# DLRM tower on one core: one transpose group earlier, ScalarE's moves and loads reordered, the last grams moved bank by bank, half of a table signalled

## The edit

It has five parts. Table 1's rest, computed by VectorE in two halves, is signalled after the first half too, and the first product with table 1 waits for that half alone. The last transpose group of tile 2 goes between the two halves of layer 2 of tile 0. ScalarE moves its first group of tile 3 ahead of its loads for tile 2, and issues three of these loads (columns 2 to 0) where it issued four; SyncE issues six where it issued five. The grams of tile 3 are moved in four pieces, one for each bank, where three were used. At the end ScalarE moves the first half of the turned pairs and VectorE the second (it was the other way round), and the last dense product of layer 1 goes behind the turning transposes.

```diff
--- before.py
+++ after.py
@@ -54,7 +54,7 @@
 
 
 BOTH = [t < LAST for t in range(TILES)]
-PIECES = [[(q, q + 1) for q in range(QUADS)] if BOTH[t] else [(0, 2), (2, 3), (3, 4)] for t in range(TILES)]
+PIECES = [[(q, q + 1) for q in range(QUADS)] for t in range(TILES)]
 PIECES_READY = [sum(len(p) for p in PIECES[:t]) for t in range(TILES + 1)]
 
 MOVED = [sum(len(p) // (1 + both) for p, both in zip(PIECES[:t], BOTH)) for t in range(TILES + 1)]
@@ -62,7 +62,7 @@
 J = 3
 NI = SLOTS // J
 
-BY_SP = range(4, NI)
+BY_SP = range(3, NI)
 
 
 HEIGHTS = [2, 5, 8, 11, 14, 18, 20, 24, 26]
@@ -163,6 +163,7 @@
         gram_cleared = sem("gram_cleared")
         hi_ready = sem("hi_ready")
         lo_ready = sem("lo_ready")
+        half_ready = sem("half_ready")
         distance_ready = sem("distance_ready")
         hot_dve_ready, hot_act_ready = sem("hot_dve_ready"), sem("hot_act_ready")
         hot_dve_used, hot_act_used = sem("hot_dve_used"), sem("hot_act_used")
@@ -363,7 +364,10 @@
                                            start=(c == 0), stop=False)
                             continue
                         begin = 0 if k > 0 else CHUNKS[0] // 2
-                        if c == begin:
+                        if k == 1 and c == 0:
+
+                            pe.wait_ge(half_ready, 1)
+                        if c == (begin if k != 1 else CHUNKS[0] // 2):
 
                             pe.wait_ge(lo_ready, SPLITS.index(k) + 1)
                         cols = slice((c - begin) * DIM, (c - begin + 1) * DIM)
@@ -513,8 +517,8 @@
             layer_1(0, True)
             turn_groups(2, range(2, GROUPS[2] - 1))
             layer_2(0, 0)
+            turn_groups(2, range(GROUPS[2] - 1, GROUPS[2]))
             layer_2(0, 1)
-            turn_groups(2, range(GROUPS[2] - 1, GROUPS[2]))
 
             grams(2)
             layer_1(1, True)
@@ -533,9 +537,10 @@
             grams(3)
             layer_3(0, LAST)
             fold()
-            for n in range(C1):
+            for n in range(C1 - 1):
                 layer_1_dense(3, n)
             turn_pairs()
+            layer_1_dense(3, C1 - 1)
             layer_1(3, False)
             for half in range(2):
                 for m in range(C2):
@@ -611,6 +616,8 @@
                                          table_hi[(k - 1) % TABLE_RING].bitcast(F32)[:, cols], ALU.subtract)
                 if part == parts - 1:
                     rest.then_inc(lo_ready, 1)
+                elif k == 1:
+                    rest.then_inc(half_ready, 1)
 
             def unit_and_tables(u, a, b):
 
@@ -652,8 +659,8 @@
                                 ).then_inc(y_done, 1)
 
             def move_zt():
-                dve.wait_ge(zt_ready, 1)
-                dve.tensor_copy(zt[LAST % 2][:, 0:2, :, :], bank_a[0:PLACES, 2, 0:2 * J * R]).then_inc(zt_dve, 1)
+                dve.wait_ge(zt_ready, 2)
+                dve.tensor_copy(zt[LAST % 2][:, 2:4, :, :], bank_a[0:PLACES, 3, 0:2 * J * R]).then_inc(zt_dve, 1)
 
             def some_pairs():
                 dve.wait_ge(fold_ready, 1)
@@ -789,8 +796,8 @@
                 act.activation(h2[:, 1, t, :], layer_2_bank(t, 1), ACT.Relu, bias=b2_sb[:, 1:2]).then_inc(h2_act, 1)
 
             def move_zt():
-                act.wait_ge(zt_ready, 2)
-                act.copy(zt[LAST % 2][:, 2:4, :, :], bank_a[0:PLACES, 3, 0:2 * J * R]).then_inc(zt_act, 1)
+                act.wait_ge(zt_ready, 1)
+                act.copy(zt[LAST % 2][:, 0:2, :, :], bank_a[0:PLACES, 2, 0:2 * J * R]).then_inc(zt_act, 1)
 
             def other_pairs():
                 act.wait_ge(fold_ready, 2)
@@ -853,8 +860,8 @@
             move_both(act, copy, gram_act, 2, (1, 3))
             store_grams(act, 2, (2, 3))
             move_h1(1)
+            move_groups(act, copy, xt_act, 3, range(0, 1))
             load_pairs(act, 2, reversed(range(BY_SP[0])))
-            move_groups(act, copy, xt_act, 3, range(0, 1))
             move_h2(1)
             move_groups(act, copy, xt_act, 3, range(1, 3))
             move_h1(2)
```

## The computation

```python
# 512 samples, 26 embedding tables with rows of 128 floats, r_dense_x is [512, 128]
e = jnp.stack([tbl_0[ids[:, 0]], ..., tbl_25[ids[:, 25]]], axis=1)
combined = jnp.concatenate([e, r_dense_x[:, None, :]], axis=1)        # [512, 27, 128]
interact = jnp.einsum('bfd,bgd->bfg', combined, combined)
z = interact[:, _TRIU_I, _TRIU_J]                                     # pairs above the diagonal
h = jnp.concatenate([z, r_dense_x], axis=1)
h = jnp.maximum(h @ W_top1 + b_top1, 0.0)                             # 479 -> 512
h = jnp.maximum(h @ W_top2 + b_top2, 0.0)                             # 512 -> 256
y = h @ W_top3                                                        # 256 -> 1
```

## Where the time went without the edit

| | |
|---|---|
| times of three executions | 102.11, 103.33, 102.02 us; median 102.11 us |
| profiled execution | 103.21 us, its span 101.4 us, granted clock 1.0 |
| TensorE (PE) busy | 95.7 us, 94% of the span, 1007 matmuls |
| VectorE (DVE), ScalarE (ACT), GpSimd (POOL) busy | 63.6, 52.3, 60.6 us |
| chain that ended last | PE 80%, DMA 7%, DVE 6%, ACT 2%, ACT's queue 2%, issue 1% |
| TensorE's longest waits | 1.1 us for ScalarE (line 444 for 789), 0.7 us for VectorE (line 412 for 590), 0.5 us for ScalarE (line 454 for 793), 0.3 us for VectorE (line 370 for 610) |

### Profiler output for the unedited kernel

How to read it: one execution, slowest core, us unless ns; L and a number is a source line. 1 busy time by engine, 2 the same in 40 slices (tenths; PEclk the granted TensorE clock), 3 DMA queues, 4 the chain that set the end, 5 groups by cost and what they waited for, 6 DMA issues and landing times.

```text
span 101.4 us, 2506 instructions
## 1 busy us (share of the span) xinstructions
PE 95.7 (94%) x1007; PEld 83.4 (82%) x1007; DVE 63.6 (63%) x131; ACT 52.3 (52%) x88; POOL 60.6 (60%) x67
## 2 busy tenths in 40 slices
PE   5998999999999999999999999979998799998992
PEld 5944888888888888899989999969997699957980
DVE  2299999899799998997599443132121225285211
ACT  3496599977967977772833421312221404363030
POOL 2777777778777777787777777777777700000000
DMA  3899989988786599622652124352343310000000
GB/s 45 328 385 398 332 251 320 277 305 304 192 254 259 125 419 373 151 57 72 181 118 63 52 57 123 126 123 63 92 158 88 95 26 0 6 0 0 6 0 1
DMA packets 8749, 15.78 MB, mean 156 GB/s; under 512 B 3881, under 2 KB 4905, under 8 KB 8738
## 3 DMA queue, kind: packets, MB, share of 16 engines
q1 hardware_dynamic: 6310, 10.85, 32.1%
q0 software_dynamic: 1920, 3.94, 14.7%
q10 hardware_dynamic: 508, 0.84, 2.8%
HBM read 14.54 MB, written 1.08 MB: 154 GB/s over the span
## 4 chain that ended last, share of the span: by engine, by line
PE 80%; DMA 7%; DVE 6%; ACT 2%; ACTq 2%; issue 1%
PE bank_a L370 14%; PE bank_a L372 13%; PE bank_a L412 13%; PE bank_m L454 8%; PE bank_m L370 7%; PE bank_m L372 6%; PE bank_t L389 6%; PE bank_m L468 5%; DMA grams<-raws 4%; DVE hot_dve L600 3%; DMA id_rows<-in_onehot_ids 3%; PE bank_m L444 2%; PE bank_t L477 2%; ACTq L259 1%; DVE table_lo L610 1%; PE bank_a L422 1%
## 5 line engine op out<-in xcount | busy, mean ns | idle before, releaser
L325 POOL DMA_INDIRECT x<-in_table,ids_sb x60 | 59.9, 998 | 19.5 <-issue 17.4
L600 DVE TENSOR_SCALAR hot_dve<-id_rows,row_id 128x1024 fp32r<-128x1024 int16 (+3 forms) x63 | 32.7, 572 | 4.1 <-DMA id_rows<-in_onehot_ids 2.9
L370 PE MATMUL bank_a<-hot_dve,table_hi 128*128 128x512 f32 x52 | 20.7, 398 | 0.3 <-DVE table_lo L610 0.3
L372 PE MATMUL bank_a<-hot_dve,table_lo 128*128 128x512 f32 x52 | 20.3, 390 | 0.0
L610 DVE TENSOR_TENSOR table_lo<-raws,table_hi 128x512 fp32r<-128x512 f32 (+3 forms) x23 | 15.5, 693 | 1.0 <-ACT table_hi L763 0.9
L763 ACT CAST table_hi<-raws 128x1024 fp32r<-128x1024 f32 (+1 forms) x11 | 12.3, 1115 | 2.1 <-DMA raws<-in_table 2.1
L454 PE MATMUL bank_m<-raws,w1p_sb 128*128 128x128 f32 x96 | 12.5, 277 | 0.5 <-ACT raws L793 0.5
L454 PEld LDWEIGHTS bank_m<-raws,w1p_sb 128*128 128x128 f32 x96 | 11.5, 192 | 0.9 <-DVE raws L656 0.7
L370 PEld LDWEIGHTS bank_a<-hot_dve,table_hi 128*128 128x128 f32 x52 | 9.8, 188 | 3.0 <-issue 1.1
L370 PE MATMUL bank_m<-hot_dve,table_hi 128*128 128x384 f32 (+2 forms) x35 | 11.6, 343 | 0.0
L372 PEld LDWEIGHTS bank_a<-hot_dve,table_lo 128*128 128x128 f32 x52 | 9.8, 188 | 1.9
(11 more groups left out here) (58 smaller groups left out, 108.0 us busy)
## 6 DMA issues: line engine op xcount, KB each, us to landing
raws<-in_table SPq DMA_DIRECT2D x8, 512.0 KB, 5.6
raws<-in_table SPq DMA_DIRECT2D x3, 640.0 KB, 4.3
x<-in_table,ids_sb POOLq DMA_INDIRECT x60, 3.9
id_rows<-in_onehot_ids SPq DMA_DIRECT2D x3, 256.0 KB, 6.3
w1p_sb<-in_w_pairs SPq DMA_DIRECT2D x1, 768.0 KB
grams<-raws ACTq DMA_DIRECT2D x6, 87.8 KB
grams<-raws SPq DMA_DIRECT2D x6, 87.8 KB
whole<-in_table SPq DMA_DIRECT2D x2, 256.0 KB, 4.2
```

The source lines that it names most:

```text
L325: pool.indirect_dma_start(x[t % 2][:, s - min(K_OF[t % 2::2]), :], None, tables[f][:, :], bass.IndirectOffsetOnAxis(ap=ids_sb[:, t, f:f + ...
L370: pe.matmul(to, table_hi[(k - 1) % TABLE_RING][:, cols], hot[:, i * width:(i + 1) * width], start=(c == 0), stop=False)
L372: mm = pe.matmul(to, table_lo[(k - 1) % TABLE_RING][:, cols], hot[:, i * width:(i + 1) * width], start=False, stop=(c == CHUNKS[u] - 1))
L600: dve.tensor_scalar(hot_dve[n % RING_DVE][:, 0:width], id_rows[u][:, :], row_id[CHUNKS[u]][:, c:c + 1], None, ALU.is_equal).then_inc(hot_d ...
```

## Timing with the edit

The kernel now needs 1.1% less time.

| | before | changed |
|---|---|---|
| median of 20 executions | 102.69 us | 101.83 us |
| range | 101.85 to 103.77 us | 100.55 to 103.21 us |
| ratio, 95% interval | | 0.9894 [0.9866, 0.9921] |
| profiled execution, its span | 103.21 us, 101.4 us | 102.59 us, 100.8 us |
| TensorE busy | 95.7 us, 94% | 96.4 us, 96% |

The ratio is a gain of 1.09 us (0.81 to 1.38 us) off 102.69 us. It leaves out the executions that lie more than 1.5% above the fastest of their own kernel, 8 of the 20 of the changed kernel and 3 of the 20 before; over all executions the medians differ by 0.86 us and the means by 0.83 us. The profiled execution of the changed kernel is one of its longer ones, so the two profiles are compared by stretches and not by their ends.

What follows compares the result with a forecast made beforehand. TensorE, busy 94% of the span, was taken as the bound, with only waits to close. The terms 0.28 + 0.65 - 0.38 + 0.1 = 0.65 us off 102.11 us gave 101.46, say 101.4 us, range 100.7 to 102.1.

Steps and rivals of the forecast that it cites:

- the 0.28 us for table 1: Near the start: signalling the first half 0.65 us sooner removes all of TensorE's 0.28 us wait for both halves.
- the -0.38 us for the sixth load: Loads of tile 2: SyncE issues six, at 0.38 us each, so the last lands about that much later after the store.
- 0.65: Ahead of the grams of tile 2: layer 2's second half covers the transpose group's copy, removing TensorE's 0.65 us wait.
- 0.1 us: At the end: the last dense product fills part of the 0.50 us wait ahead of layer 1; about 0.1 us counts.
- ScalarE's order: Ahead of layer 1 of tile 2: TensorE's 1.15 us wait for ScalarE turns mostly into a wait for loads.
- The end: Tile 3: moves ending sooner gain 0.1 us at most; the last dense product counts about 0.1 of its 0.2 us.

## Afterwards

### Why the prediction was right in its direction and short in its size

The forecast was 101.4 us from 102.11 us, a gain of 0.65 us, with 0.28 + 0.65 - 0.38 + 0.1 us as its terms. Measured were 1.09 us (0.81 to 1.38 us) by the ratio, 0.86 us by the medians of all executions, and a median of 101.83 us, inside the range. In part that is luck. The forecast started from 102.11 us, the median of three executions, and the median of twenty was 102.69 us: a start 0.58 us too low and a gain too small partly cancel in the time. And two of the four terms, the 0.28 us for table 1 and the -0.38 us for the sixth load, were not borne out in the profile of the changed kernel and nearly cancel in the sum; the other two, 0.65 and 0.1 us, were.

**The main cause is the transpose group of tile 2 moved between the halves of layer 2.** Alone it takes the kernel from 102.76 to 101.42 us, a ratio of 0.9885 [0.9817, 0.9953], as much as the whole change (0.9894). Two more kernels with the group moved measured 0.9895 [0.982, 0.9969] and 0.9854 [0.979, 0.9918], and none of the five without it measured under 0.996. One kernel speaks against it: the changed kernel without the signal for half of table 1 keeps the moved group and measured 0.9997 [0.996, 1.0035]. Before, TensorE had nothing left to do while VectorE copied the last group, and stood 0.65 us ahead of the grams of tile 2. With the second half of layer 2 behind the transposes, that copy is covered: from the transposes behind the grams of tile 1 to the grams of tile 2 it is 6.87 us instead of 7.59 us. The prediction had this step and its 0.65 us; the stretch measured 0.72 us less, and nothing was given back.

**ScalarE's order was a wait moved, not removed, as predicted, but the price of the sixth load was not borne out.** The step said that the 1.15 us of TensorE's wait for ScalarE would turn into a wait for the loads of tile 2. It did: alone, this edit made 0.23 us of the one and 1.30 us of the other, and the time stayed (1.0006 [0.996, 1.0053]). The loads wait for the stored grams, and no order of ScalarE makes those come sooner. The term of -0.38 us, one more issue by SyncE added to the last landing, has no steady size. Where TensorE stood over 0.2 us for these loads, it began layer 1 of tile 2 3.81 and 4.10 us after the stores were signalled with five loads by SyncE, and 3.67, 3.92 and 4.10 us with six: no difference. The last packet of SyncE's loads ended 0.24 us later with six on the average, in ranges that overlap (2.98 to 3.30 us with five, 3.16 to 3.40 us with six). With ScalarE's order alone the stretch from the grams of tile 2 to layer 1 came out 0.36 us longer, as the term has it; in the changed kernel's profile it came out 0.10 us shorter, and the changed kernel with five loads by SyncE measured 0.9895, with six 0.9894. So the price lies somewhere from nothing to 0.4 us, and why it varies is not shown.

**Half of table 1: a gain taken as certain that depends on the execution.** TensorE waited 0.28 us until VectorE had both halves of table 1's rest, and the prediction took all of it as gained by signalling the first half too. That wait exists only where the four products ahead of it, eight matrix passes, take 3.67 us. Without the signal it stands at 0.28 us in all four such profiles, and in none of those where they took 3.9 us or more. In all three profiles with the signal they took 4.10 to 4.37 us and ended at 9.30 to 9.49 us, when both halves were done (8.87 to 9.03 us), and the signal was worth nothing in two of them and 0.1 us at most in the third. No profile shows the signal behind passes of 3.67 us, so that it would give the 0.28 us there is not shown. The passes tell the clock's rise: the trace's record of the granted clock opens at full level, 2.4 GHz, at 4.1 and 5.0 us where the passes took 3.67 us (the profile of the kernel before has no such record), at 5.8 to 6.6 us where they took 3.93 to 4.37 us, and at 7.0 us where they took 4.47 and 4.54 us. The passes were longer by about half the time between their start and this opening: by 0.70 us for 1.46 us in the changed kernel, and by 0.87 us for 1.76 us with ScalarE's order alone. TensorE had run its warm-up products without a pause from 1.12 us on in all of them. The Trainium skill, page "TensorE: Matmul & The Clock Gate", Part 1, says that the number of slow products differs between runs of one kernel, since what the gate looks at is not aligned with the kernel's start; the traces agree, with a rise anywhere from 4.1 to 7.0 us.

**The end came as predicted.** VectorE's moves, in four pieces instead of three, ended 0.4 us sooner against TensorE's last gram, but the folding transposes wait for layer 3's products on TensorE itself: 1.38 us against 1.39 us. The dense product moved into a wait gave 0.10 us of its 0.22 us. Alone these edits measured 1.0012 [0.9961, 1.0062].

**What stays open.** The traces account for 0.72 us from the group and 0.10 us from the dense product. The group alone measured 1.18 us (0.48 to 1.88 us), more than its 0.72 us, though the interval holds them. A part may come from the store of tile 2's grams, which lies ahead of ScalarE's wait and the loads. It took 3.7 to 3.9 us in four of the five profiles with the group moved (4.67 us in the fifth), and 4.1 to 5.0 us in the five profiles without it and with the usual warm-up. The store's time goes with the end of a 16 KB instruction transfer of TensorE's program: up to 1.7 us after the stores' issue they were quick, from 1.9 us on slow. All five profiles with a quick store have spans of 99.8 to 100.2 us and the six with a slow one 100.8 to 102.3 us. The run that moved this transfer, by halving the size of the warm-up products and doubling their number, had the quickest store, 3.57 us, and no wait for ScalarE; but its ratio, 0.9972 [0.993, 1.0014], can't be told from no change, and its smaller products are a second change. A transfer that is itself held up by the stores would look the same. So the tie is shown in the traces, and that the group's move brings it about is not. Nor do the ratios add up: the changed kernel without the half signal measured 0.9997 [0.996, 1.0035], about 1 us above what its profile and the changed kernel's ratio allow (0.6 us by the means of all executions). Executions of one kernel lie up to 2 us apart, which is more than any edit here; the passes at the start differ by up to 0.87 us and the store by up to 1.46 us between the profiles.

### What to carry to other kernels

Where TensorE waits for the copy of its own last transposes, put independent products behind those transposes: here the gain was the whole wait, for no work. Before a wait is counted as a gain, look for what is waited for next on the same chain: a wait for ScalarE ahead of loads that come no sooner only changes its name (1.15 us for ScalarE became 1.30 us for the loads). And a wait of 0.3 us near the start of a kernel should be read from more than one profile, as the clock's rise can fill it. Where executions of one kernel lie 2 us apart, one profile of each kernel is not enough to add up a gain of 1 us.

### What the runs showed of the hardware

- The same eight passes at the start took 3.67 to 4.54 us, in step with the record of the clock at full level, which opened between 4.1 and 7.0 us.
- TensorE's instructions come in transfers of 16 KB, eight over the span for its 1007 products and 1007 weight loads, which the profile books on the same 16 DMA engines as data. The one near the stores took 0.9 to 1.8 us, and the stores' time, 3.57 to 5.03 us, went with its end: 3.57 to 3.91 us where it ended by 1.7 us after their issue, 4.12 to 5.03 us where it ended later. The Trainium skill, page "Runtime: NRT & Kernel Launch", section "Instruction fetch mechanics", states blocks of 16 KiB (256 instructions) fetched by a queue of the sequencer while it runs; the traces agree in the size (0.13 MB in eight transfers over the span of before). The page calls the cost mostly hidden. No wait of TensorE is put down to it here, but a store beside the transfer may not be free of it.
